# Adding weighted expert answers to the output rows in DRAM, counting slots with running sums, and one engine for the key blocks

## What was changed

- Each slot row gets one more number, the gate of its token for that expert; ScalarE multiplies an answer with it as it takes it out of PSUM.
- x itself is stored to the output before the blocks. GpSimd's indirect DMAs add the blocks' answers to the output rows in DRAM, each issued when the one before has landed; rows that hold no token have an index out of bounds and are left out. The answers' DRAM buffer, its fetches, VectorE's sums and the eight stores at the end are gone.
- The counts over tiles are made by VectorE as running sums in three doubling steps, and TensorE takes two products instead of fifteen behind the first.
- The gates are worked out ahead of the slots instead of behind the table of blocks.
- There are five buffers for a block's rows instead of four.
- All key blocks of the first layer's attention are made by VectorE.

```diff
--- before.py
+++ after.py
-ROW = D + 1
+ROW = D + 2
-XG, XT6 = 4, 3
+XG, XT6 = 5, 3
...
-        back6 = take(TILES, TOPK, D)
...
+        runs6 = [take(TILES, E1) for _ in range(3)]
...
-        answers = nc.dram_tensor("moe_answers", (TOPK * TOKENS + NB * P, D), F32).ap()
+        tokens = out.rearrange("t p d -> (t p) d")
@@ sync
+            sp.wait_ge(sem("a5_done"), TILES)
+            load("stored", out.rearrange("t p d -> p t d"), xs[:])
...
                 if i >= XG:
                     sp.wait_ge(sem("xnT_ps"), N6 + TILES + i - XG + 1)
                     sp.wait_ge(sem("m6_ids"), i - XG + 1)
+                    sp.wait_ge(sem("m6_y"), i - XG + 1)
                 load_block(i)
-            for n in range(2):
-                sp.wait_ge(sem(f"m6_answered{n}"), len(range(n, NB, 2)) * 16)
-            for t in range(TILES):
-                load(f"m6_xg{t // 2}", back6[:, t].rearrange("p k d -> p (k d)"),
-                     answers[t * TOPK * P:(t + 1) * TOPK * P].rearrange("(p k) d -> p (k d)", k=TOPK))
-            for t in range(TILES):
-                sp.wait_ge(sem("m6_sum"), t + 1)
-                load("stored", out[t], xs[:, t, :])
-            sp.wait_ge(sem("stored"), TILES * 16)
+            sp.wait_ge(sem("m6_answered"), NB * 16)
@@ gpsimd
-            root(N2)
-            key_blocks(work2, "a2", 0)
-            root(N2 + 1)
-            for t in range(1, TILES):
-                if t + 1 < TILES:
-                    root(t + (N2 + 1))
-                key_blocks(work2, "a2", t)
+            with pool.Fori(0, TILES) as t:
+                root(t + N2)
...
             for t in range(TILES):
                 pool.wait_ge(sem("m6_copied"), t + 1)
+                pool.wait_ge(sem("m6_gate"), 1)
                 for k in range(TOPK):
                     n = k * TILES + t
                     pool.indirect_dma_start(out=slots, out_offset=bass.IndirectOffsetOnAxis(ap=islot6[:, n:n + 1], axis=0),
                                             in_=stage6[:, k, t], in_offset=None).then_inc(sem("m6_slotted"), 16)
+            pool.wait_ge(sem("stored"), 16)
             for i in range(NB):
                 pool.wait_ge(sem("m6_ids"), i + 1)
                 pool.wait_ge(sem("m6_y"), i + 1)
-                pool.indirect_dma_start(out=answers, out_offset=bass.IndirectOffsetOnAxis(ap=iback6[:, i:i + 1], axis=0),
-                                        in_=y6[i % 2], in_offset=None).then_inc(sem(f"m6_answered{i % 2}"), 16)
+                if i:
+                    pool.wait_ge(sem("m6_answered"), i * 16)
+                pool.indirect_dma_start(out=tokens, out_offset=bass.IndirectOffsetOnAxis(ap=iback6[:, i:i + 1], axis=0),
+                                        in_=y6[i % 2], in_offset=None, bounds_check=TOKENS - 1, oob_is_err=False,
+                                        compute_op=ALU.add).then_inc(sem("m6_answered"), 16)
@@ scalar
                 if i >= 2:
-                    act.wait_ge(sem(f"m6_answered{i % 2}"), i // 2 * 16)
-                act.activation(y6[i % 2], (psB, psC)[i % 2][:, 0:D], ACT.Copy).then_inc(sem("m6_y"), 1)
+                    act.wait_ge(sem("m6_answered"), (i - 1) * 16)
+                act.activation(y6[i % 2], (psB, psC)[i % 2][:, 0:D], ACT.Identity, scale=xg6[i % XG][:, D + 1:D + 2]
+                               ).then_inc(sem("m6_y"), 1)
@@ vector
-            def key_blocks(w, pre):
+            def key_blocks(w, pre, both=False):
                 for c in range(KC):
-                    ins = tt(w["kbd"][:, 1, c], bc(w["kT"][:, c, 1], 1, HH), bc(headmask[:], 2, LQ), ALU.mult)
+                    for j in range(0 if both else 1, NJ):
+                        ins = tt(w["kbd"][:, j, c], bc(w["kT"][:, c, j], 1, HH), bc(headmask[:], 2, LQ), ALU.mult)
                 ins.then_inc(sem(pre + "_kbdV"), 1)
...
-                key_blocks(w, "a2")
+                key_blocks(w, "a2", both=True)
...
-            ts(best6, best6, 1.5, None, ALU.is_lt).then_inc(sem("m6_best"), 1)
-            dve.wait_ge(sem("m6_best"), 1)
+            ch(ts(best6, best6, 1.5, None, ALU.is_lt))
+            was = best6
+            for n, run in enumerate(runs6):
+                d = 1 << n
+                ch(dve.tensor_copy(run[:, 0:d], was[:, 0:d]))
+                ins = tt(run[:, d:], was[:, d:], was[:, 0:TILES - d], ALU.add)
+                if n < 2:
+                    ch(ins)
+                was = run
+            ins.then_inc(sem("m6_best"), 1)
             ch(tt(pick6[:, 1], best6, pick6[:, 0], ALU.subtract))
+            ch(tt(prod6, pick6, bc(logit6, 1, TOPK), ALU.mult))
+            ch(dve.tensor_reduce(top6, prod6, AX.X, ALU.add))
+            tt(gap6, top6[:, 1], top6[:, 0], ALU.subtract).then_inc(sem("m6_gap"), 1)
+            dve.wait_ge(sem("m6_ratio"), 1)
+            ch(ts(lead6, gap6, 1.0, None, ALU.add))
+            ch(dve.reciprocal(lead6, lead6))
+            ch(dve.tensor_copy(stage6[:, 0, :, D + 1], lead6))
+            tt(stage6[:, 1, :, D + 1], gap6, lead6, ALU.mult).then_inc(sem("m6_gate"), 1)
             dve.wait_ge(sem("m6_routed_ps"), TILES + 1)
...
-            ch(tt(prod6, pick6, bc(logit6, 1, TOPK), ALU.mult))
-            ch(dve.tensor_reduce(top6, prod6, AX.X, ALU.add))
-            tt(gap6, top6[:, 1], top6[:, 0], ALU.subtract).then_inc(sem("m6_gap"), 1)
-            dve.wait_ge(sem("m6_ratio"), 1)
-            ch(ts(gate6[:, 0], gap6, 1.0, None, ALU.add))
-            ch(dve.reciprocal(gate6[:, 0], gate6[:, 0]))
-            ch(tt(gate6[:, 1], gap6, gate6[:, 0], ALU.mult))
...
-                row = xg6[i % XG][:, D:ROW]
-                ch(ts(apart6[:, i:i + 1], row, float(TOPK * TOKENS), float(i * P), ALU.is_ge, ALU.mult))
-                tt(iback6[:, i:i + 1], row, apart6[:, i:i + 1], ALU.add).then_inc(sem("m6_ids"), 1)
+                dve.tensor_copy(iback6[:, i:i + 1], xg6[i % XG][:, D:D + 1]).then_inc(sem("m6_ids"), 1)
...
-            for t in range(TILES):
-                dve.wait_ge(sem(f"m6_xg{t // 2}"), len(range(t // 2, NB, XG)) * 16 + 32)
-                for k in range(TOPK):
-                    ins = stt(out=xs[:, t, :], in0=back6[:, t, k], scalar=gate6[:, k, t:t + 1], in1=xs[:, t, :],
-                              op0=ALU.mult, op1=ALU.add)
-                    if k + 1 < TOPK:
-                        ch(ins)
-                ins.then_inc(sem("m6_sum"), 1)
@@ tensor
-                pe.wait_ge(sem("a2_kbdG"), t + 1)
                 pe.wait_ge(sem("a2_kbdV"), t + 1)
...
             mm(psC[:, 0:TILES * E1], below6, best, start=True, stop=False, skip_group_check=True)
-            for d in range(1, TILES):
-                mm(psC[:, d * E1:TILES * E1], ones6, best[:, 0:(TILES - d) * E1], start=False, stop=d == TILES - 1,
-                   skip_group_check=True)
-            for t in range(TILES):
-                ins = mm(psC[:, TILES * E1:TILES * E1 + E1], ones6, best6[:, t], start=t == 0, stop=t == TILES - 1)
-            ins.then_inc(sem("m6_routed_ps"), 1)
+            mm(psC[:, E1:TILES * E1], ones6, run[:, 0:(TILES - 1) * E1], start=False, stop=True, skip_group_check=True)
+            mm(psC[:, TILES * E1:TILES * E1 + E1], ones6, runs6[-1][:, TILES - 1], start=True, stop=True
+               ).then_inc(sem("m6_routed_ps"), 1)
```

More of the change, by code:

```diff
@@ L40 @@
 NB = TOPK * TILES + E1 - 1
-ROW = D + 1
+ROW = D + 2
 TOKENS = TILES * P
 SLOTS = E1 * TOKENS + (NB - TOPK * TILES) * P
-BLANK6 = 2 * P + TOPK * TILES + E1 + TILES + NB
+BLANK6 = 2 * P + TILES + E1 + TILES + NB
 CONST6 = BLANK6 + ROW
-XG, XT6 = 4, 3
+XG, XT6 = 5, 3
 F0 = E0 * I0
@@ L258, in perceiver @@
         y6 = [take(D) for _ in range(2)]
-        take = carve(relbuf)
-        back6 = take(TILES, TOPK, D)
         take = carve(region3[:, 0:4608])
@@ L271, in perceiver @@
         pick6, prod6 = (take(TOPK, TILES, E1) for _ in range(2))
-        slot6, top6, gate6 = (take(TOPK, TILES) for _ in range(3))
-        gap6, apart6 = take(TILES), take(NB)
+        slot6, top6 = (take(TOPK, TILES) for _ in range(2))
+        gap6, lead6 = take(TILES), take(TILES)
+        runs6 = [take(TILES, E1) for _ in range(3)]
         count6, need6, prev6, upto6 = (take(E1) for _ in range(4))
@@ L281, in perceiver @@
         below6, ones6 = take(P), take(P)
-        ids6, base6, steps6, order6 = take(TOPK, TILES), take(E1), take(TILES), take(NB)
+        ids6, base6, steps6, order6 = take(TILES), take(E1), take(TILES), take(NB)
         blank6 = take(ROW)
@@ L1419, in _ @@
             dve.wait_ge(sem("m6_const"), 16)
-            ch(dve.tensor_copy(stage6[:, :, :, D], ids6))
+            ch(dve.tensor_copy(stage6[:, :, :, D], bc(ids6, 1, TOPK)))
             dve.wait_ge(sem("rstd"), N6 + TILES + 1)
@@ L2082, in _ @@
             best = best6.rearrange("p t e -> p (t e)")
+            run = runs6[-1].rearrange("p t e -> p (t e)")
             mm(psC[:, 0:TILES * E1], below6, best, start=True, stop=False, skip_group_check=True)
-            for d in range(1, TILES):
```

(13 more changed lines are left out.)

## The program it belongs to

```python
def _L1_ffn_ref(x, w12, w3, gate_w):
    TOP_K = 2
    scores = jnp.einsum('btd,ed->bte', x, gate_w)
    topk_scores, topk_idx = jax.lax.top_k(scores, TOP_K)
    topk_probs = jax.nn.softmax(topk_scores, axis=-1)
    total_probs = jnp.sum(jax.nn.one_hot(topk_idx, E) * topk_probs[..., None], axis=-2)
    h12 = jnp.einsum('btd,ehd->bteh', x, w12)
    h1, h2 = (h12[..., :H], h12[..., H:])
    hidden = jax.nn.silu(h1) * h2
    expert_out = jnp.einsum('bteh,edh->bted', hidden, w3)
    return jnp.sum(total_probs[..., None] * expert_out, axis=-2)

x = x + _L1_ffn_ref(_layernorm(x, axis=-1), L1_ffn_w12, L1_ffn_w3, L1_ffn_gate_w)
```

## Baseline

| what | us |
|---|---|
| time, median of 3 runs (1388.01 to 1389.88) | 1388.99 |
| profiled execution, its time | 1389.11 |
| its span | 1387.3 |
| TensorE busy (90% of the span) | 1242.2 |
| VectorE busy (59%) | 821.8 |
| ScalarE busy (47%) | 657.2 |
| GpSimd busy (12%) | 165.0 |
| chain that ended last: TensorE's share | 66% |
| a tile's two key blocks on VectorE at 207.48 | 2.14 |
| its other two on GpSimd at 207.53 | 3.00 |
| the same operation on VectorE, median in the fifth stage, one | 0.691 |
| GpSimd's 16 slot scatters, first to last issue | 1205.35 to 1224.55 |
| first block's transpose | 1230.51 |

### One profiled run, no edit

The page is one execution under the profiler, slowest core; times in us unless marked ns, Lnnn a source line. Parts: engine busy times, 40 slices in busy tenths (PEclk is TensorE's granted clock), DMA queues, the critical chain, the costliest instruction groups (busy, mean ns, idle before and its releaser), DMA issues.

```text
span 1387.3 us, 30167 instructions
## 1 busy us (share of the span) xinstructions
PE 1242.2 (90%) x12514; PEld 834.5 (60%) x12514; DVE 821.8 (59%) x1817; ACT 657.2 (47%) x1110; POOL 165.0 (12%) x196
## 2 busy tenths in 40 slices
PE   5996997999999999999999999999977995449994
PEld 3674675555656666666666666666655663426663
DVE  2443885565467677767767776776754886302223
ACT  2331332333266666667666666766644552112221
POOL 0001321000010100101010010101002221221111
PEclk9998997899999999999999999999998998569998
DMA  7776000100190000000000000000004562021113
GB/s 296 276 292 204 1 1 0 48 0 0 51 252 26 26 26 16 11 26 25 26 26 26 13 14 26 26 26 1 1 17 119 202 205 83 23 69 46 43 39 110
DMA packets 46095, 94.31 MB, mean 68 GB/s; under 512 B 6834, under 2 KB 35890, under 8 KB 42644
## 3 DMA queue, kind: packets, MB, share of 16 engines
q1 hardware_dynamic: 42836, 86.68, 19.3%
q0 software_dynamic: 1872, 5.12, 1.0%
q10 hardware_dynamic: 1264, 0.72, 0.2%
HBM read 72.28 MB, written 20.23 MB: 67 GB/s over the span
## 4 chain that ended last, share of the span: by engine, by line
PE 66%; issue 17%; DVE 8%; ACT 3%; DMA 2%; POOL 2%; SPq 1%; POOLq 0%; DVEq 0%; ACTq 0%
PE psA L1831 10%; PE psS L1818 8%; PE psC L1845 7%; PE psD L1779 6%; PE psS L2105 6%; PE psD L1786 6%; PE psB L1831 4%; PE psB L1773 2%; PE psB L2123 2%; PE psC L2123 1%; PE psA L1533 1%; POOL moe_slots L636 1%; PE psS L1681 1%; DMA rel_scratch<-relbuf 1%; PE psB L1538 1%
## 5 line engine op out<-in xcount | busy, mean ns | idle before, releaser
L1221 DVE TENSOR_SCALAR_CACHE_REDUCE arena<-psS 128x1604 f32<-128x1604 f32 x128 | 234.0, 1828 | 160.4 <-PE psS L1818 160.3
L808 ACT ACTIVATE arena<-arena,least 128x1604 f32<-128x1604 f32 x128 | 209.0, 1633 | 29.2 <-DVE arena L1221 29.2
L1831 PEld LDWEIGHTS psA<-ident,arena 128*128 128x128 f32 x1024 | 114.6, 141 | 98.2 <-issue 68.6
L1831 PE MATMUL psA<-ident,arena 128*128 128x128 f32 x1024 | 162.6, 281 | 6.6 <-ACT arena L815 5.8
L815 ACT ACTIVATE arena<-psA 128x512 f32<-128x512 f32 x128 | 76.4, 597 | 108.5 <-PE psA L1831 108.5
L1818 PE MATMUL psS<-relbuf,region 32*128 32x400 f32 (+1 forms) x1024 | 122.2, 546 | 0.6 <-ACT relbuf L796 0.6
L1845 PE MATMUL psC<-arena 128*32 128x128 f32 (+1 forms) x3328 | 115.5, 275 | 1.0 <-DVE cT L1245 1.0
L1831 PE MATMUL psB<-ident,arena 128*128 128x128 f32 (+1 forms) x640 | 112.7, 274 | 0.0
L1779 PE MATMUL psD<-region,x_wk 128*32 128x401 f32 x984 | 105.5, 500 | 0.8 <-DVE arena L1215 0.7
L802 ACT ACTIVATE relbuf<-psD,x_k 128x401 f32<-128x401 f32 x120 | 71.4, 595 | 66.9 <-PE psD L1779 66.9
L1786 PE MATMUL psD<-x_wv,region 128*128 128x256 f32 (+1 forms) x390 | 101.5, 380 | 0.0
(11 more groups left out here) (359 smaller groups left out, 1973.9 us busy)
## 6 DMA issues: line engine op xcount, KB each, us to landing
arena<-in_ctx SPq DMA_DIRECT2D x8, 1664.0 KB, 6.9
arena<-in_ctxT SPq DMA_DIRECT2D x8, 1601.0 KB, 10.3
arena<-in_L_ffn_w SPq DMA_DIRECT2D x8, 1536.0 KB, 6.6
region<-in_ctxT SPq DMA_DIRECT2D x16, 600.0 KB, 4.1
moe_slots<-region SPq DMA_DIRECT2D x1, 9123.5 KB, 39.0
rel_scratch<-relbuf SPq DMA_DIRECT2D x18, 256.0 KB, 2.2
relbuf<-rel_scratch SPq DMA_DIRECT2D x64, 64.0 KB, 1.9
region<-in_ctxT SPq DMA_DIRECT2D x16, 200.5 KB, 2.5
```

Source lines behind the costliest of these rows:

```text
L808: act.activation(p4[p % 2], p4[p % 2], ACT.Exp, bias=least4[:, p % 2:p % 2 + 1], scale=-1.0, accum_out=total4[:, j, p:p + 1]).then_inc(sem ...
L1221: ts(p4[p % 2].rearrange("p (r k) -> p r k", r=QTR), psS[:, :].rearrange("p (r k) -> p r k", r=QTR)[:, :, 0:WQ], -1.0, None, ALU.mult, ALU ...
L1831: ins = pe.transpose((psA, psB)[g % 2][0:KEYS4[k], i_ * P:(i_ + 1) * P], p4[p % 2][:, k * P:k * P + KEYS4[k]], ident[:])
```

## A guess before measuring

TensorE was taken to bound the second mixture, its 23 blocks 5.7 us apart. From 1389.0 us, 11.7 behind the blocks and 3.3 ahead of them were subtracted, giving 1374.0 us, range 1371.0 to 1379.0.

## Timing with the edit

The kernel now needs 1.2% less time.

The changed kernel took 1373.68 us, median of 5 runs (1366.71 to 1375.81), against 1389.70 us for the kernel before (1388.01 to 1390.06): a ratio of 0.9882 with a 95% interval of 0.9854 to 0.9909, 16.0 us less. The profiled run is the shortest of the five, 1366.71 us with a span of 1364.9 us, so the two traces lie 22.4 us apart, 6 us more than the medians. Both numbers have to be explained.

A forecast was written before the change was run, and what follows sets the result against it.

The forecast's parts named there:

- the end of the kernel: Behind the second mixture's blocks: of 15.7 us only the last adding DMA is left, 11.7 us saved.
- The chain of adds: Beside the second mixture's blocks: chained adds have 5.7 us each, need about 4, so the chain stays hidden.
- The rival, in which the adds set the pace: Second mixture's blocks: an add takes 7.5 us with its issue, 172 us instead of 131, ending near 1420 us; slower 0.07.
- The counting: Ahead of the second mixture's blocks: running sums, two products and gates make 3.8 us instead of 7.1, 3.3 us saved.
- The step that failed: First attention's key blocks: VectorE makes all four at 0.69 us each against GpSimd's 3.00; even, within 1 us in total.

## Looking back

### Why the prediction was right in its total, and where it missed

The forecast was 1374.0 us, the time 1373.68 us. The total fits better than its terms: one was 1.5 us too large, one 0.5 us too small, and one that was called nothing is 3.9 us. What they left short, 2.9 us, is less than the 3.4 us by which two measurements of the changed kernel differ (medians of 1373.68 and 1370.25 us), so the hit within 0.4 us is luck.

**The main cause** of the gain is the end of the kernel. It used to fetch the answers, add them and store eight tiles after the last block, 16.9 us from the last copy out of PSUM to the end of the span. With the answers added to the output in DRAM as they come, 6.7 us are left, 10.2 less. With this part of the change alone the kernel took 1379.0 us beside 1390.0 us for the kernel before. The forecast was 11.7 us, so the term was right in kind and 1.5 us too large. It put the last add's landing at 3.5 us and the wait for the add ahead at 0.5 us, and let the span end with that landing. Measured were 2.7 us and 0.33 us, and 2.35 us still passed between that landing and the end of the span (1364.87 - 1359.82 - 2.7), with adds as with plain writes in their place. Before, the last store landed 0.4 us ahead of the end. The 2.7 us hang on the data: the last three blocks hold no token, and their adds moved 0.00 MB. Adds that carried 0.12 MB and more landed after 3.8 to 3.9 us. Were the last two blocks full, the wait and the landing would each be 1.1 us longer and the gain at the end near 8 us instead of 10.2, by an estimate from these numbers.

**The chain of adds stays hidden**, as forecast. An adding DMA landed 3.7 us after its issue in the median, the blocks come every 5.82 us, and in the whole kernel GpSimd's wait ended once with the DMA ahead, at the very end. With plain writes in place of the adds the blocks came no closer. The rival, in which the adds set the pace, put one at 7.5 us, twice what was measured. That they wait for each other at all is no matter of speed: the page "DMA: Bandwidth & Descriptors" of the Trainium skill says in its section "Rules for kernel authors" that an accumulating DMA reads its destination and writes it later, so that what another DMA writes there in between is lost, and advises to wait for the earlier one's semaphore. No run here shows that loss.

**The counting** was forecast at 3.3 us saved and measured at 3.8: 3.56 instead of 7.35 us from the ranking to the first use of the counts, and 46.2 instead of 49.9 us up to the first block. With the running sums alone the kernel took 1384.7 us beside 1390.0. The gates ahead of the slots cost 0.4 us of that, as without them the same stretch was 3.16 us.

**The step that failed** is the one on the key blocks: VectorE making all four alone was called even with two engines making two each, within 1 us. With this part alone the kernel took 1386.1 us beside 1390.0 us, 3.9 us less (ratio 0.9968, 0.9952 to 0.9984). The forecast held four times 0.69 us, 2.76 us, against GpSimd's 3.00 us. The four took 2.50 us, as each begins before the one ahead has ended, and VectorE's next operation, a norm, was left out of the sum. That norm took 1.13 us beside GpSimd's operation and 0.41 us without it. The tile went from 12.56 to 12.19 us, eight of them from 81.2 to 78.2 us from first to last result. That is 3.0 of the 3.9 us. Of the rest, 1.4 us came behind the last tile, where the sixteen matmuls that open the mixture's products took 8.5 to 8.6 us in all four traces with VectorE alone and 9.95 to 10.11 us in the three others, and 0.5 us were lost ahead of the first result. In the trace of before the norm at 209.54 ends at 210.67, 0.14 us after GpSimd's operation does. The multiply ahead of it, which reads two tiles in SBUF, took 1.53 us beside GpSimd's and 0.69 us alone. The page "SBUF — State Buffer" of the Trainium skill says in its section "SBUF: two separate sides" that VectorE and GpSimd share a pair of ports under an exclusive lock. By that page of the Trainium skill a GpSimd operation holds it, and so does a VectorE operation in a two-port mode or with two inputs in SBUF (the latter only against a GpSimd operation that reads SBUF), for the whole instruction, while the other "fully blocks". The trace agrees for that multiply, which was held up; for the norm it agrees with an operation that could only finish once GpSimd had, if the norm runs in such a mode, which no run here shows.

**The wander of the clock** was not in the forecast's terms at all. The profiled run of the changed kernel was 22.4 us shorter than that of before, the medians 16.0 us. The parts that the change explains are 10.2 at the end, 3.7 up to the first block and 3.9 in the first attention and mixture, 17.8 in all, which lies inside both measured intervals (12.6 to 20.3 us in the first measurement, 14.2 to 22.9 in the second one). The rest of the 22.4 us lies in stretches where the clock fell at other moments: another 1.7 us in the first attention and mixture, 1.5 in the blocks' first products, 1.4 in the second attention, which took 146.4 us in this trace and 151.6 us in another of the same kernel. The 1.5 us are in the twelve matmuls at the head of the blocks, which took 8.23 us before and 6.70 and 7.44 in the two traces of the changed kernel. TensorE's wait ahead of the blocks was no shorter (27.3 us before, 27.7 after), and the same twelve took 6.89 us with the running sums alone and 8.22 with the key blocks alone. Whether the change has a share in them is not shown. The 1.7 us are a fall of the clock: in the traces of before and of each part alone it was 0.50 for a while between 146 and 151 us, and it was 1.00 there in both traces of the changed kernel. But it fell there too, from 149.5 to 152.5 us, in the kernel with plain writes, which leaves this stage as the changed kernel has it. So it is not the change that settles this fall, and what brings it about is open.

### What to carry to other kernels

When a scatter of partial results is followed by a fetch, a sum and a store, an adding indirect DMA into the final rows, issued as each part is ready, takes that whole end off the path. The condition is that one add's landing, counted from its issue, and the 0.9 us from there to the next issue (1359.82 - 1356.27 - 2.7) are shorter than the distance between two parts, here 3.7 + 0.9 against 5.82 us. When an operation is moved from GpSimd to VectorE, price the stretch up to the next engine's wait, with VectorE's neighbouring operations in it, and not only the operation that moves: what stands beside GpSimd's work in the trace is longer than it is alone. The second attention of the changed kernel still shares its key blocks between the two engines, and its norms take 1.13 us there; the same move was not tried on it. A gain of a few us needs the parts measured alone and a cut of the traces by stage; one profiled pair said 22 us where the medians said 16.

### What the runs showed of the hardware

- An indirect DMA of up to 128 rows of 1 KB that adds in DRAM takes 1.56 us of GpSimd and lands 3.7 us after its issue (2.7 to 4.4); the same with plain writes takes 0.98 us and lands after 2.5. When all its rows are out of bounds the issue is as long, 1.56 and 0.98 us, and the landing is 2.7 and 2.1 us. The bounds check that drops rows costs about 0.02 us of issue, as the kernel before, which had none, took 0.96.
- Between the landing of the last indirect DMA and the end of the span 2.35 us pass, where the kernel ends with one of GpSimd. Where it ended with a store of SyncE's queue, before, it was 0.4 us (issued at 1385.2, landed after 1.7, span 1387.3). What fills the 2.35 us the trace doesn't show.
- Where TensorE has little to do between the first attention and the first mixture, the granted clock is 0.50, its level of 1.2 GHz, in both kernels, and in these traces it came back sooner in the changed one. In the kernel before:

```profile
236.00:246.00 10.00, 4.57 (x25) 2.76 (x22) 3.13 (x13) 0.77 (x2) 0.55 (x1) 0.50 0.30 92
246.00:256.00 10.00, 10.00 (x19) 4.62 (x20) 6.78 (x32) 2.65 (x4) 0.55 (x1) 0.69 0.21 73
```

In the changed kernel, where that stage ends 4.3 us sooner:

```profile
236.00:246.00 10.00, 6.69 (x15) 3.47 (x15) 4.83 (x25) 2.25 (x4) 0.55 (x1) 0.54 0.51 166
246.00:256.00 10.00, 9.81 (x35) 5.13 (x35) 5.92 (x22) 3.87 (x8) 0.55 (x1) 1.00 0.00 0
```

These windows hold different work, so their counts of matmuls don't compare. The same sixteen matmuls of 128x512, from 246.40 us in the one and from 242.10 in the other, took 9.95 us where the clock stayed at 0.50 until about 252 us, and 8.60 us where it was 1.00, 2.4 GHz, from about 245 us on.
